# Scores of the 8-headed attentions by matmuls of 32 rows, four heads at a time into four banks, and a newly computed order of work

## The diff under test

The block-diagonal `kD`, its clearing (`zeros`) and its DMAs (`k_move`) go. `kT` gets a second buffer, so that there is one per attention in turn, and `S` multiplies 32 rows of `qT` by the same 32 rows of `kT`, one head and one graph at a time, 128 columns. An item is now one of the four heads of a half (`h`), over all four pairs of graph and half (`g`), and the four items are computed together, the heads in turn, each into its own bank. The rings of `e` and `p16` grow to 8 and 4 items. The model behind the order has new durations in ns (occupied, until done), handovers by the engine that waits, a port that some DVE and POOL steps share, and many more priorities; orders and banks of all steps come out anew.

```diff
-E_RING = 3
-P_RING = 2
+E_RING = 2 * N_ITEMS
+P_RING = N_ITEMS
...
-HOP = {"SP": 2.6, "PE": 0.21, "ACT": 0.1, "DVE": 0.16, "POOL": 0.15}
-OWN_HOP = {"SP": 2.6, "PE": 0.0, "ACT": 0.15, "DVE": 0.13, "POOL": 0.0}
+MOVED = {"load": 780, "load_adj": 450, "load_cols": 200, "load_rows": 5200, "w_load": 1600}
+HOP = {"SP": 100, "PE": 50, "ACT": 40, "DVE": 40, "POOL": 85}
+SHARED = {"bias": "DVE", "apply": "DVE", "rescale": "DVE", "widen": "DVE", "affine": "POOL", "add_row": "POOL", "v_low": "POOL",
+          "norm": "POOL", "h_lo": "POOL", "w_lo_pool": "POOL"}
...
-WARM = 6.9
+WARM = 1500
...
-        k = op("k", s, l, 0, x, *ready[f"k{l}"], nth("S", 1, 0))
+        k = op("k", s, l, 0, x, *ready[f"k{l}"], nth("S", 2, N_ITEMS - 1))
...
-        keys = op("k_move", s, l, 0, op("k_lo", s, l, 0, ("k_hi", s, l, 0)), zeros[n % 2])
+        keys = op("k_lo", s, l, 0, ("k_hi", s, l, 0))
...
+        for j in range(N_ITEMS):
+            op("S", s, l, j, *((keys, queries) if j == N_ITEMS - 1 else (k, q)), ("S", s, l, j - 1) if j else nth("S", 1, N_ITEMS - 1), nth("P", 2, N_ITEMS - 1))
...
-            S = op("S", s, l, j, keys, queries, ago("S", 1), ago("P", E_RING))
-            mask = op("mask", s, l, j, S, ("bias", s, 0, 0) if l == 0 else ("edges", s, 0, 0), ago("exp", N_ITEMS))
+            mask = op("mask", s, l, j, ("S", s, l, N_ITEMS - 1), ("bias", s, 0, 0) if l == 0 else ("edges", s, 0, 0), ago("exp", N_ITEMS))
...
-        kD = [sb(f"kD{n}", [P, 2, C, B, HC, P], F32R) for n in range(2)]
+        kT = [sb(f"kT{n}", [P, 2, C, R], F32R) for n in range(2)]
...
-                elif name == "k_move":
...
-                    for h in range(HC):
-                        q = slice(h * HD, (h + 1) * HD)
-                        sp.dma_start(kD[turn(s, l)][q, :, :, :, h, :].bitcast(F32).rearrange("p a c b k -> p (a c b) k"),
-                                     kT[q].rearrange("p a c (b k) -> p (a c b) k", b=B)).then_inc(keys_in[turn(s, l)].sem, 16)
...
-                elif name == "zeros":
-                    nc.gpsimd.memset(kD[s][:].bitcast(F32), 0.0).then_inc(zeroed.sem, 1)
...
                 elif name == "S":
-                    b, c = i // C, i % C
-                    n = turn(s, l)
-                    if i == 0:
-                        took(("q", s, l, 0))
-                        pe.wait_ge(*keys_in[n].at(("k_move", s, l, 0)))
-                    enter(op)
-                    last = three(flat(op), lambda p: qT[n][:, p, c, b * P:(b + 1) * P],
-                                 lambda p: kD[n][:, p, c, b].rearrange("p h k -> p (h k)"), True, True)
+                    if i == N_ITEMS - 1:
+                        n = turn(s, l)
+                        took(("k", s, l, 0))
+                        took(("q", s, l, 0))
+                        for h in range(HC):
+                            enter(("S", s, l, h))
+                        for g in range(B * C):
+                            b, c = g // C, g % C
+                            for m, (a, k) in enumerate(((1, 0), (0, 1), (0, 0))):
+                                for h in range(HC):
+                                    q = slice(h * HD, (h + 1) * HD)
+                                    last = mm(by_block(("S", s, l, h))[:, g], qT[n][q, a, c, b * P:(b + 1) * P], kT[n][q, k, c, b * P:(b + 1) * P],
+                                              start=m == 0, stop=m == 2)
```

More of the change, by code:

```diff
@@ L86 @@
 STEPS = {
[L87 to L95, removed]
+    "SP": {"load": (500, 1900), "load_adj": (500, 1900), "load_cols": (500, 1900), "load_rows": (960, 1900), "w_load": (480, 1900),
+           "store": (500, 2150)},
[3 rows of a table added]
@@ new lines @@
+    "ACT": {"T_hi": (487, 590), "T_full": (478, 600), "k_hi": (715, 835), "q_hi": (715, 835), "v_hi": (496, 605), "v_mid": (528, 640),
+            "exp": (1000, 1135), "P_hi": (478, 590), "gelu": (715, 830), "h_hi": (524, 630), "qk_out": (760, 840), "exp1": (700, 808),
+            "P1_out": (270, 380), "u_out": (490, 600), "w_hi": (520, 630)},
+    "DVE": {"bias": (1325, 1405), "edges": (1430, 1500), "stats": (1136, 1160), "apply": (643, 725), "T_lo": (600, 685), "k_lo": (786, 868),
+            "q_lo": (786, 868), "v_rest": (602, 680), "mask": (953, 1090), "P_lo": (598, 677), "O_out": (534, 612), "o_add": (790, 870),
+            "y_add": (609, 692), "mask1": (457, 595), "p_inv": (264, 345), "rescale": (792, 870), "w_lo": (600, 682), "w_col": (68, 150),
+            "w_row": (330, 410), "widen": (1530, 1615)},
@@ L96 @@
+    "POOL": {"consts": (850, 980), "rstd": (790, 740), "affine": (2580, 2640), "add_row": (1230, 1290),
+             "v_low": (1110, 1140), "norm": (1010, 1055), "h_lo": (1230, 1290), "w_lo_pool": (1230, 1290)},
 }
 ENGINE = {name: engine for engine, steps in STEPS.items() for name in steps}
-COST = {name: cost for steps in STEPS.values() for name, cost in steps.items()}
-HOP = {"SP": 2.6, "PE": 0.21, "ACT": 0.1, "DVE": 0.16, "POOL": 0.15}
-OWN_HOP = {"SP": 2.6, "PE": 0.0, "ACT": 0.15, "DVE": 0.13, "POOL": 0.0}
@@ L122 @@
-EARLIER_IN = {0: 4.0, 1: -1.0, 2: -38.5, 3: -28.5, 4: -67.0, 5: 6.0, 6: 3.5, 7: 3.0, 8: -346.0, 9: 9.5, 10: -30.0,
[6 rows of a table removed]
+STEP = {name: step for steps in STEPS.values() for name, step in steps.items()}
+STEP_IN = {("T_hi", "0"): (722, 825), ("T_hi", "0m"): (722, 825), ("T_lo", "0"): (790, 870), ("T_lo", "0m"): (790, 870),
+           ("qk_out", 4): (490, 600), ("stats", 1): (1860, 1942), ("stats", 2): (1860, 1942), ("stats", 4): (1860, 1942),
+           ("o_add", 0): (600, 680), ("o_add", 3): (600, 680), ("p_inv", 4): (70, 150), ("S1", 4): (888, 1053)}
@@ new lines @@
+MOVED = {"load": 780, "load_adj": 450, "load_cols": 200, "load_rows": 5200, "w_load": 1600}
+HOP = {"SP": 100, "PE": 50, "ACT": 40, "DVE": 40, "POOL": 85}
+SHARED = {"bias": "DVE", "apply": "DVE", "rescale": "DVE", "widen": "DVE", "affine": "POOL", "add_row": "POOL", "v_low": "POOL",
+          "norm": "POOL", "h_lo": "POOL", "w_lo_pool": "POOL"}
+TABLE_LOAD = 1300
+TABLE = {"exp": "exp", "exp1": "exp", "gelu": "gelu"}
+WARM = 1500
+SHORT_GAP = 600
+FIRST_FILLER, FILLER = 430, 320
+PATIENCE = 20
@@ new lines @@
+EARLIER = {'A': 51778, 'O': 99618, 'O_out': -57935, 'P': 911, 'P1': -107576, 'P1_out': -16429, 'P_hi': -441708, 'P_lo': -15354, 'S': 426071, 'S1':
+    -201341, 'T': 452151, 'T_full': 1778, 'T_hi': -80376, 'T_lo': 352670, 'add_row': -15129, 'affine': 130220, 'apply': 631, 'bias': 17905,
+    'edges': 11726, 'exp': -3950, 'exp1': -1169, 'gelu': 67692, 'h': -201021, 'h_hi': -84722, 'h_lo': 109759, 'k': -31807, 'k_lo': 120179,
+    'k_move': 54391, 'load': 8421, 'load_adj': 9245, 'load_cols': -17364, 'load_rows': -19181, 'mask': -19279, 'mask1': 114492, 'norm': 3663,
+    'o_add': 221, 'q': -66323, 'q_hi': 133322, 'q_lo': -548196, 'qk': 269436, 'qk_out': 46525, 'rescale': -40593, 'rstd': 249393, 'stats': 9967,
+    'store': -182808, 'u': -41391, 'u_out': -56137, 'v': -263370, 'v_hi': -34231, 'v_low': -41755, 'v_mid': -13180, 'v_rest': -13, 'w_col':
+    152183, 'w_hi': -651183, 'w_lo': 20451, 'w_lo_pool': -372334, 'w_mm': -892090, 'w_row': 4849, 'widen': 15917, 'y': -16231, 'y_add': 56541,
+    'zeros': -9642}
@@ new lines @@
+EARLIER_IN = {(0, '0'): -20005, (0, '0a'): 89732, (0, '0m'): 48170, (0, '3a'): -40168, (0, 'mid'): -25433, (0, 0): 169493, (0, 1): 745611, (0, 2): 468185,
[5 rows of a table added]
+EARLIER_AT = {('A', 1): 122774, ('O', 0): 1128440, ('O', 3): -321216, ('O_out', 0): 337024, ('O_out', 3): -6027, ('P', 0): -83924, ('P', 3): -31485,
[4 rows of a table added]
+    ('T_hi', 1): 3342, ('T_hi', 2): 67226, ('T_hi', 3): 116458, ('T_hi', 4): 100430, ('T_lo', '0'): 910, ('T_lo', '0a'): -34006, ('T_lo', '0m'):
+    -180, ('T_lo', '3a'): 46179, ('T_lo', 1): 130626, ('T_lo', 2): -59227, ('T_lo', 4): -170297, ('add_row', '0'): -241220, ('add_row', 'mid'):
+    13198, ('add_row', 3): -37214, ('add_row', 4): -9167, ('affine', 3): 1175, ('apply', '0'): 10701, ('apply', 'mid'): 92184, ('apply', 3):
+    -44498, ('bias', 0): 280842, ('edges', 0): -770915, ('exp', 0): -57965, ('exp', 3): 42125, ('exp1', 1): 50423, ('exp1', 2): -45320, ('exp1',
+    4): -242176, ('gelu', 0): -109325, ('h', 0): -24756, ('h_hi', 0): -50611, ('h_lo', 0): 3948, ('k', 0): -27012, ('k_hi', 0): -2124, ('k_hi',
+    3): 57287, ('k_lo', 0): 15989, ('k_move', 0): -74314, ('k_move', 3): 7589, ('load', 0): 8124, ('load_adj', 0): -433, ('load_cols', 0): 7934,
+    ('load_rows', 0): 596, ('mask', 0): 7187, ('mask', 3): 78293, ('mask1', 1): 92690, ('mask1', 2): 1024, ('mask1', 4): -37845, ('norm', 0):
+    9047, ('norm', 3): 65789, ('o', 0): -153207, ('o', 3): -332493, ('o_add', 0): -146819, ('o_add', 1): 72863, ('o_add', 3): 32889, ('p_inv',
+    1): 141305, ('p_inv', 2): 59456, ('p_inv', 4): 66763, ('q', 0): 280, ('q', 3): -183744, ('q_hi', 0): 5119, ('q_hi', 3): 13272, ('q_lo', 0):
+    66408, ('q_lo', 3): 3300, ('qk', 1): -4867, ('qk', 2): 131676, ('qk', 4): 16000, ('qk_out', 1): -184494, ('qk_out', 4): 96763, ('rescale',
```

(158 more changed lines are left out.)

17 lines of the change are left out of this document (1 added, 16 removed), and 18 rows, old and new, of tables (EARLIER_AT, EARLIER_IN, STEPS).

## The computation

```python
q = (nx @ wq + bq).reshape(b, s, H, HD).transpose(0, 2, 1, 3)      # H = 8, HD = 32
k = (nx @ wk + bk).reshape(b, s, H, HD).transpose(0, 2, 1, 3)
...
scores = jnp.einsum('bhqd,bhkd->bhqk', q, k) / np.sqrt(HD) + bias
attn = jax.nn.softmax(scores, axis=-1)
out = jnp.einsum('bhqk,bhkd->bhqd', attn, v)
...
x1 = residual + (out @ wo + bo)
return x1 + jax.nn.gelu(_ln(x1) @ w1 + b1) @ w2 + b2               # layer 0 alone
```

## The kernel as it stood

| | before |
|---|---|
| time, median of 3 runs | 276.62 us (276.52 to 277.68) |
| profiled execution, span of the slowest core | 274.4 us |
| spans of the 8 cores in it | 271.5 to 274.4 us |
| PE busy | 244.1 us (89%), 1952 matmuls |
| PE weight loads busy | 228.8 us (83%) |
| DVE busy | 220.4 us (80%), 771 instructions |
| ACT busy | 165.1 us (60%), 423 |
| POOL busy | 121.5 us (44%), 113 |
| clearing of `kD` on POOL (two memsets, between 9 and 26 us) | 3.5 us each |
| the 32 DMAs from `kT` to `kD`, issue to landing, median | 2.8 us |
| mean granted clock of TensorE, 8 cores | 0.947 to 0.961 |
| chain that ended last | PE 53%, DVE 33%, issue 6%, ACT 4%, DMA 2% |

### Its profile

How to read it: one execution, slowest core, us unless ns; L and a number is a source line. 1 busy time by engine, 2 the same in 40 slices (tenths; PEclk the granted TensorE clock), 3 DMA queues, 4 the chain that set the end, 5 groups by cost and what they waited for, 6 DMA issues and landing times.

```text
span 274.4 us, 5731 instructions; the slowest of 8 cores (271.5 to 274.4 us)
## 1 busy us (share of the span) xinstructions
PE 244.1 (89%) x1952; PEld 228.8 (83%) x1952; DVE 220.4 (80%) x771; ACT 165.1 (60%) x423; POOL 121.5 (44%) x113
## 2 busy tenths in 40 slices
PE   7529797998998999999999999999999799899780
PEld 7429687997997999999999999998898699698670
DVE  4697999479949996572559866899999999999865
ACT  1304577168898779565747677664398676824330
POOL 2856666266568413644233430134173221647511
PEclk9958996589999999999999999999999999999996
DMA  5972511536352000000000030011130030000211
GB/s 135 279 219 68 146 33 34 148 85 166 116 155 79 2 0 5 0 2 0 2 0 2 0 81 0 2 38 35 45 76 2 0 79 2 0 2 0 79 39 38
DMA packets 19357, 15.07 MB, mean 55 GB/s; under 512 B 1280, under 2 KB 19200, under 8 KB 19200
## 3 DMA queue, kind: packets, MB, share of 16 engines
q1 hardware_dynamic: 19328, 14.70, 20.3%
HBM read 9.45 MB, written 1.05 MB: 38 GB/s over the span
## 4 chain that ended last, share of the span: by engine, by line
PE 53%; DVE 33%; issue 6%; ACT 4%; DMA 2%; SPq 1%; POOLq 0%; POOL 0%; DVEq 0%
PE bank L670 13%; PE bank L672 12%; PE bank L671 12%; DVE bank L993 6%; PE bank L750 4%; PE bank L777 3%; DVE stats L1050 3%; DVE xn L1062 2%; PE bank L726 2%; DMA adj<-in_adj 2%; DVE x L1132 2%; PE bank L791 2%; DVE p L989 2%; PE bank L857 2%; DVE neg_max L993 2%
## 5 line engine op out<-in xcount | busy, mean ns | idle before, releaser
L993 DVE CUSTOM_DVE_ANT_0 bank<-bank,bias 128x128 f32<-128x128 f32 x152 | 39.2, 319 | 8.1 <-PE bank L840 5.3
L628 POOL TENSOR_TENSOR rstd<-var_eps,minus_half 128x2 f32<-128x2 f32 x24 | 18.8, 785 | 55.9 <-DVE var_eps L1056 55.3
L924 ACT ACTIVATE e<-bank,neg_max 128x128 f32<-128x128 f32 x128 | 36.3, 389 | 9.0 <-DVE neg_max L993 8.9
L648 POOL TENSOR_TENSOR x<-x,rows_all 128x512 f32<-128x512 f32 x16 | 20.5, 1291 | 20.7 <-PE bank L750 16.6
L661 POOL TENSOR_TENSOR hT<-h,hT 128x512 fp32r<-128x512 f32 x16 | 20.7, 1303 | 18.4 <-ACT hT L948 18.1
L670 PE MATMUL bank<-xT,w_w 128*128 128x256 f32 x80 | 23.7, 296 | 0.5 <-DVE xT L989 0.4
L929 ACT ACTIVATE p<-bank 128x512 f16<-128x512 f32 x32 | 19.3, 611 | 5.8 <-PE bank L777 5.7
L670 PE MATMUL bank<-xT,w_k 128*128 128x256 f32 x48 | 14.8, 308 | 8.9 <-DVE xT L1082 8.9
L672 PE MATMUL bank<-xT,w_w 128*128 128x256 f32 x80 | 22.5, 281 | 0.0
L671 PE MATMUL bank<-xT,w_w 128*128 128x256 f32 x80 | 22.5, 281 | 0.0
L989 DVE TENSOR_TENSOR p<-bank,p 128x512 f16<-128x512 f32 x32 | 21.0, 680 | 1.4 <-ACT p L929 1.4
(11 more groups left out here) (133 smaller groups left out, 897.3 us busy)
## 6 DMA issues: line engine op xcount, KB each, us to landing
kD<-kT SPq DMA_DIRECT2D x32, 128.0 KB, 2.8
stage<-in_L_gnn_w SPq DMA_DIRECT2D x8, 256.0 KB, 3.8
rows_all<-in_rows SPq DMA_DIRECT2D x1, 1536.0 KB, 13.1
x<-in_x SPq DMA_DIRECT2D x4, 256.0 KB, 4.6
out<-x SPq DMA_DIRECT2D x4, 256.0 KB, 2.1
adj<-in_adj SPq DMA_DIRECT2D x4, 128.0 KB, 5.0
stage<-in_L_gnn_WcT SPq DMA_DIRECT2D x2, 256.0 KB, 2.9
stage<-in_L_gnn_Wo SPq DMA_DIRECT2D x2, 256.0 KB, 2.8
```

The lines of the kernel that those rows point to most:

```text
L628: power = nc.gpsimd.tensor_tensor(rstd[s][:, :], var_eps[s][:, :], minus_half[:, :], ALU.pow)
L648: nc.gpsimd.tensor_tensor(x[s][:, :, :], x[s][:, :, :], row.unsqueeze(1).broadcast_to([P, B, D]), ALU.add).then_inc(row_added.sem, 1)
L924: last = activation(e[:, item(s, l, i) % E_RING, h, :], by_head(u)[:, h], ACT.Exp, scale=-1.0, bias=neg_max[:, b, n:n + 1])
L993: return V.tensor_tensor_reduce(out=scores, in0=scores, in1=mask, op0=ALU.add, op1=ALU.min, scale=-scale, scalar=GREATEST, accum_out=neg)
```

## Timing with the edit

Faster: a run takes 2.5% less time than it did.

The kernel after takes 270.43 us, median of 4 runs, against 277.15 us for the kernel before on the same chip; the ratio is 0.9745, with a 95% interval of 0.9691 to 0.9798.

The account below looks back on a forecast made before the run. PE was taken to bound the kernel through its middle, with DVE as full from 180 to 210 us. 276.6 + 6 - 5 - 6 = 272 us; predicted 271.5 us, range 260 to 283.

Parts of the forecast that it names:

- More TensorE work: Score matmuls of eight attentions: 4.0 us each, 1.2 us more; about 10 us of PE, 6 where PE is full.
- Clears and moves: Two POOL clears, key tile copies and the wait for them removed: about 5 us less, at first attentions and the last.
- The newly computed order: Order with measured handovers and shared port: 6 us back from PE idle time and slow clock, first 60 and last 35 us.
- The path to the slow side: Scores take 5.1 us per attention, four banks starve the others, new order gains nothing: 286 us; chance of slower 0.29.

## Looking back

### Why the prediction was right in its time and wrong in its terms

The forecast was 271.5 us, and 270.4 was measured. It came as 276.6 us, plus 6 for more TensorE work, minus 5 for clears and moves, minus 6 for a better order. The second term had the right size; the first had the wrong sign, and the third is not borne out by any run. The two errors nearly cancelled, so the total was near by luck.

**More TensorE work, +6 us: wrong, about -7.** I took the start-to-start distance of four 128-column transposes, 0.11 us, as the pace of the small score matmuls if nothing overlaps, 5.1 us per attention, and 2.8 us or less if groups of 32 rows overlap; from these I took 4.0 us, against 2.8 before. It takes 1.56 us at full clock. The 48 matmuls follow each other on different groups of 32 rows and in four banks, and start 0.027 us apart. With the loop order changed so that twelve in a row use the same rows and the same bank, they start 0.087 us apart at full clock, an attention takes 4.4 us, and the kernel took 308.6 us in one run. So the step that failed was to count on so little overlap: four row groups in turn start 3.2 times as densely as one. With scores 512 columns wide put back in the same place the kernel took 1.0005 times the time of before, against 0.9745: the short scores are worth 7.2 us of 276.7, by the intervals 5 to 9. The Trainium skill, page "TensorE: Matmul & The Clock Gate", Part 3 on packing small matmuls, says that matmuls on different row groups run concurrently; the two loop orders here agree, 0.027 against 0.087 us, though they differ in the banks too.

**Clears and moves, -5 us: the size held, not its reason.** Without both, the kernel before took 0.9842 times its time, 4.4 us less; with the two POOL clears alone put back it took 1.0000 times. So it is the clears, and the 32 DMAs under the key tile cost nothing measurable. The path is one I hadn't drawn: while POOL clears for 3.5 us, a DVE step on the adjacency takes 3.42 us instead of 0.28. The next three DVE steps, held up until then, run beside POOL's steps on the weights and take 1.34 to 1.37 us each instead of 0.28 to 0.42. The low part of the first `xT` comes late behind them, and PE's first projection starts at 17.9 to 18.9 us; without clears it starts at 13.0 to 15.3. Everything from there to the end is as long as before, 255.4 us on the slowest core against 255.5. I had placed part of the gain at the last attentions; there was none there. The Trainium skill, page "SBUF — State Buffer", section "Who interferes with whom", calls the port pair of VectorE and GpSimd an exclusive lock; the step of 3.42 us, which ends 0.15 us behind the clear, agrees with it.

**The newly computed order, -6 us: not found as a gain.** Wide scores and no clears in the new arrangement (order, larger rings, four banks together, more filler matmuls) took 1.0005 times the time of before, in the old one 0.9842. With wide scores the new arrangement thus costs 1.6%, 4.5 us, by the intervals 3 to 6. It starts PE's first projection earlier, at 11.8 to 13.2 us against 13.0 to 15.3, but from there to the end it takes 259.6 to 264.9 us against 252.8 to 255.4. One cost can be seen: no mask starts before all of an attention's scores, and with wide scores DVE waited six times for them, 9.6 us in all. In the kernel after, whose scores are short, that wait is 1.9 us. Its order was also computed for scores of 1.1 us, which the wide ones are not. So how much of the 4.5 us is left in the kernel after stays open, and no run isolates what the new order is worth with short scores. With the short scores and the old scheduler and priorities, and one more wait in the masks, the kernel took 294.4 us.

Outright: the kernel is 2.5% faster because POOL no longer holds DVE up at the start (-4.4 us), and because an attention's scores, on four groups of 32 rows and in four banks, take 1.56 us in the place of 3.0 (-7.2 us in the new arrangement). The step between, from the old arrangement to the new with wide scores, was +4.5 us. The three add up to -7.1 us, 2.55% of 276.7, but they must: they are the differences along one path through four kernels. Along another path they would be others, as the short scores, four banks together and one more wait in the masks made 294.4 us of 272.6 under the old scheduler and priorities, without clears. The path to the slow side, 286 us, rested on 5.1 us per attention and did not come; with the serial loop order an attention takes 4.4 us at full clock.

### What to carry to other kernels

Where a contraction has 32 rows, let neighbouring matmuls take different row groups and different banks; here the loop order alone decided between 0.027 and 0.087 us each. Look for a POOL step beside a stretched DVE step in the first microseconds, where nothing hides it: the list of waits names the tile that came late, not the clear. And when several terms of a forecast are large, a right total proves none of them; put each back alone, and remember that the price of one depends on what the others were when it was measured.

### What the runs showed of the hardware that was not expected

- 48 float32 matmuls of 32 rows and 128 columns, over four row groups and into four banks in turn, start 0.027 us apart at full clock, though each has its own weight load of 0.187 us; with twelve in a row on one row group and into one bank, 0.087 us apart.
- In that serial order the granted clock fell from 1.00 to 0.50 (1.2 GHz) while PE was busy with the scores without a gap, as at 241 us on the slowest core; its mean over the kernel was 0.89 to 0.93, against 0.945 to 0.982 with the four row groups in turn.
- A DVE TENSOR_SCALAR from int32 to float32 of 128 x 256 took 3.42 us beside a POOL MEMSET of 3.52 us, and 0.28 us without. A DVE TENSOR_TENSOR of 128 x 256 in float32 took 1.37 us beside a POOL TENSOR_TENSOR of 1.44 us, and 0.42 us without.
- The 32 DMAs from `kT` to `kD`, 128 KB and 2.8 us to landing each, cost nothing that can be measured: with the clears in place, the kernel without these DMAs took 1.0000 times the time of the kernel with them (0.9971 to 1.0029).
